# Stacked attentions: the row maxima's parts by GpSimd with queries on partitions, turned by a product, sent from SBUF to SBUF

## The chip, the cores and the metric

The kernel runs on one core of one Trainium2 chip. The metric is device time in microseconds of one execution. Engines: PE is TensorE, DVE is VectorE, ACT is ScalarE, POOL is GpSimd, SP is SyncE, which here only issues DMAs.

## The reference, cut to what matters

Eight stages work on x, 16 batches of 256 tokens by 256 features: four times an attention and then a feed-forward stage. Three of the attentions have 16 heads and run through the same function: L0 (masked, heads of 16), the one inside L0's feed-forward (L0f, latent, heads of 8, followed by a router) and L2 (rope, heads of 16). For each batch and head

```python
scores = q @ k.T * scale            # 256 queries x 256 keys
attn = softmax(scores + mask)       # over the keys
out = attn @ v
```

and in L0f, behind the attention, `probs = softmax(mla_out @ router_w + router_b)` and its two largest entries.

## The kernel before

`stacked_attention` computes a batch of 16 heads on TensorE with the scores once as rows (queries on partitions, `scores`) and once turned (keys on partitions, `turned_scores`). From the first VectorE takes each query's maximum, negated, into `nmax` (`row_max`). The second is what goes through the exponential, and there the maximum must be subtracted along the free axis. This is done inside the product: f32 values are split into three bf16 parts (`split_step`), the parts of Q and K are stacked on partitions in `qs` and `ks` (rows 0 to 95), and three more rows, M0 = 96 to 98, hold the three parts of the negated maxima in `qs` against ones in `ks`.

The parts of Q and K go from SBUF to DRAM and back to be stacked (`store_parts`, `load_stack`). The row maxima, called tops, are brought from queries on partitions to heads on partitions in two groups of 8 heads (g = 0 and 1): TensorE transposes them into the bank `epi` (`turn_tops`), ScalarE copies them to `mrow` (8 x 256, `copy_tops`), GpSimd splits them (`split_tops`), SyncE stores them to DRAM and loads them to `qs` (`store_tops`, `load_tops`).

The order of work is written out by hand. One `body` per engine handles a step of the pipeline: in slot h (0 to 15) TensorE does the turned scores of head h + 1 of batch c, the scores of head h of batch c + 1, and by slot number the value products (`pv`), the turning back, the projections of batch c + 2 (`pro_fill`, slots in `pro_at`) and the epilogue of batch c - 1 (`epi_fill`, slots in `epi_at`). Group 0 of batch c + 1 is turned in slot 8, group 1 of batch c in slot 0. Turned scores of head 0 and 8 wait for the tops' DMA, scores of head 0 for the stacks' DMA. Queues: SyncE issues every DMA in program order and stands at each wait; its body was

```python
store_tops(1, batch(i, k)); load_tops(1, batch(i, k))
stream(batch(i, k + 3))
store_parts("k", batch(i, k + 2)); load_stack("k", batch(i, k + 2))
store_tops(0, batch(i, k + 1)); load_tops(0, batch(i, k + 1))
store_parts("q", batch(i, k + 2)); load_stack("q", batch(i, k + 2))
```

GpSimd's body is `split_tops(1)`, the split of K, in L0 alone the split of Q too (elsewhere VectorE splits Q in the slots of `split_slots`), `split_tops(0)`, the two operations for the norm's `rstd`, and the bias. The epilogue of L0f has six jobs, of which the third computes the router's logits; VectorE then routes (`route`) and the fourth job turns the result, `comb`.

Of the kernel before, what the change touches and what calls it, by code (L numbers as in the profile page):

```python
# [22 lines left out]
P = 128  # L23
# [2105 lines left out]
def stacked_attention(nc, keep, S, dram, cfg):  # L2129
# [13 lines left out]
    M0 = 96  # L2143
# [7 lines left out]
    with ExitStack() as ctx:  # L2151
# [11 lines left out]
        mrow, mleft, mpart = sb("mrow", [8, SEQ]), sb("mleft", [8, SEQ]), sb("mpart", [8, 3, SEQ], BF16)  # L2163
# [11 lines left out]
        tops_dram = dram["top_parts"]  # L2175
# [42 lines left out]
        with nc.Block() as block:  # L2218
            @block.sync
            def _(sp):  # L2220
# [32 lines left out]
                def store_tops(g, b):  # L2253
                    n, rnd, buf = b

                    sp.wait_ge(S["tops_split"], 2 * n + g + 1)
                    sp.dma_start(tops_dram[buf, g].rearrange("r h s -> h r s"), mpart[:, :, :]
                                 ).then_inc(S["tops_stored"], 16)

                def load_tops(g, b):  # L2260
                    n, rnd, buf = b
                    sp.wait_ge(S["tops_stored"], 16 * (2 * n + g + 1))
                    sp.dma_start(qs[buf][M0:M0 + 3, 8 * g:8 * g + 8, :], tops_dram[buf, g]
                                 ).then_inc(S["tops_in"][buf], 16)

                def body(i, k, a, p, e):
                    store_tops(1, batch(i, k))
                    load_tops(1, batch(i, k))
# [7 lines left out]
                    if a:  # L2276
                        store_tops(0, batch(i, k + 1))
                        load_tops(0, batch(i, k + 1))
                    if p:
                        store_parts("q", batch(i, k + 2))  # L2280
                        load_stack("q", batch(i, k + 2))
# [13 lines left out]
                store_tops(0, batch(0, 0))  # L2295
                load_tops(0, batch(0, 0))
# [5 lines left out]
            def _(pool):  # L2302
# [12 lines left out]
                def split_tops(g, n):  # L2315
                    pool.wait_ge(S["tops_copied"], 2 * n + g + 1)

                    wait(pool, S["tops_stored"], 16 * (2 * n + g))
                    for r in range(4):
                        split_step(r, pool, add, mrow[:, :], mleft[:, :], [mpart[:, i, :] for i in range(3)],  # L2320
                                   S["tops_link"], 3 * (2 * n + g), S["tops_split"])

                def body(i, k, a, p, e):
                    c = 3 * i + k
                    split_tops(1, c)
# [4 lines left out]
                    if a:  # L2330
                        split_tops(0, c + 1)
# [32 lines left out]
                split_tops(0, 0)  # L2364
# [5 lines left out]
            def _(dve):  # L2370
# [99 lines left out]
                for b in range(3):  # L2470
                    nc.vector.memset(v[b][:, :, :, HD:HD + 1], 1.0)
                    ins = nc.vector.memset(v[b][:, :, :, HD + 1:VW], 0.0)
                ins.then_inc(S["setup"], 1)
# [22 lines left out]
            def _(act):  # L2496
# [20 lines left out]
                def copy_tops(g, n):  # L2517
                    act.wait_ge(S["tops_filled"], 2 * n + g + 1)
                    wait(act, S["tops_split"], 2 * n + g)
                    nc.scalar.copy(mrow[:, :], epi[0:8, 0:SEQ]).then_inc(S["tops_copied"], 1)  # L2520
# [14 lines left out]
                def body(i, k, a, p, e):  # L2535
                    c = 3 * i + k
                    for h in range(16):
# [3 lines left out]
                        if h == 0:  # L2541
                            copy_tops(1, c)
# [7 lines left out]
                        if h == 8 and a:  # L2550
# [21 lines left out]
            def _(pe):  # L2572
# [14 lines left out]
                def turned_scores(h, b):  # L2587

                    n, rnd, buf = b
                    if h % 8 == 0:  # L2590
                        pe.wait_ge(S["tops_in"][buf], 16 * (2 * rnd + h // 8 + 1))
# [36 lines left out]
                def turn_tops(g, b):  # L2628
                    n, rnd, buf = b
                    pe.wait_ge(S["row_max"], 16 * n + 8 * (g + 1))  # L2630
# [7 lines left out]
                    for t in range(QT):  # L2638
                        mm = nc.tensor.transpose(epi[0:8, t * P:(t + 1) * P], nmax[buf][:, t, 8 * g:8 * g + 8],
                                                 keep["ident"][:, :])  # L2640
# [20 lines left out]
                def body(i, k, a, p, e):  # L2661
                    c = 3 * i + k
                    for h in range(16):
# [8 lines left out]
                        if h == 0:  # L2672
# [8 lines left out]
                        if h == 8 and a:  # L2681
# [16 lines left out]
                for h in range(16):  # L2698
                    scores(h, batch(0, 0))
                    if h == 8:  # L2700
# [549 lines left out]
```

## Time and profile before

| | us |
|---|---|
| median of 3 runs | 5709.54 (5709.49 to 5710.92) |
| the profiled execution | 5698.16 |
| its span, first to last instruction | 5696.4 |
| PE busy in the span | 4216.9 (74%) |
| DVE busy | 2973.5 (52%) |
| ACT busy | 2062.2 (36%) |
| POOL busy | 1517.3 (27%) |

The shares are averages over eight stages with different limits. Of the three stages that the change touches, L0 lies from the start to about 580 us, L0f from there to about 1190, L2 from about 3330 to 3950. A step of the loop, one batch, takes some 31 us in L0 and L0f and 34 in L2.

### The profile page before, as it was taken

The page shows a single profiled execution, that of the slowest core. Times are in us where ns is not written, and L with a number is a line of the kernel's source. Part 1 is how long each engine was busy: PE and PEld are TensorE (multiplying, and loading weights), DVE is VectorE, ACT ScalarE, POOL GpSimd, SP SyncE. Part 2 cuts the span into 40 slices and gives each one's busy share as a digit, 9 for nine tenths or more (in the row PEclk, how much of TensorE's full clock was granted, in tenths as well). Part 3 has the DMA queues.
Part 4 walks back from the last instruction along what each step waited for, and adds up shares of the span by engine and source line. Part 5 has one row for each costly group of instructions (what it writes and reads, how often), then busy time and mean ns, then how long its engine had stood idle before and what let it go on. Part 6 is the DMA issues. An engine that isn't in the chain of part 4 may idle for free. (4 is left out here: it accounts for less than half of the span.)

```text
span 5696.4 us, 85095 instructions
## 1 busy us (share of the span) xinstructions
PE 4216.9 (74%) x24860; PEld 2912.5 (51%) x24861; DVE 2973.5 (52%) x8540; ACT 2062.2 (36%) x4644; POOL 1517.3 (27%) x1650
## 2 busy tenths in 40 slices
PE   4777388836946999997555827777979999995706
PEld 2554155514734777775435715554646666663305
DVE  4665367722443555555662246664216556555586
ACT  2667034311213555553111203333114444442371
POOL 5554423231031000001774533332100000000061
PEclk7999589868978999998777969998989999997958
DMA  4443322231125000000105943332000000001001
GB/s 108 88 84 66 94 52 49 47 114 64 64 75 185 5 6 6 4 4 23 55 5 150 250 116 76 76 75 53 0 26 5 6 4 6 6 0 46 0 0 59
DMA packets 216213, 306.33 MB, mean 54 GB/s; under 512 B 36983, under 2 KB 173007, under 8 KB 207794
## 3 DMA queue, kind: packets, MB, share of 16 engines
q1 hardware_dynamic: 177970, 258.19, 17.2%
q0 software_dynamic: 27648, 36.18, 2.6%
q10 hardware_dynamic: 10368, 9.44, 0.5%
q8 instruction: 80, 1.31, 0.1%
q14 instruction: 147, 1.20, 0.1%
HBM read 192.44 MB, written 140.12 MB: 58 GB/s over the span
## 5 line engine op out<-in xcount | busy, mean ns | idle before, releaser
L481 DVE TENSOR_REDUCE L1nmax<-L1score 128x2 f32<-128x512 f32 x256 | 174.7, 683 | 237.7 <-PE L1score L376 237.7
L1746 POOL DMA_INDIRECT x_slots<-L1fh,L1fslot_of x256 | 255.0, 996 | 79.4 <-issue 79.1
L1047 DVE TENSOR_REDUCE L3nmax<-L3score 128x1 f32<-128x512 f32 x256 | 173.9, 680 | 163.8 <-PE L3score L373 163.8
L314 ACT COPY L3pT<-L3ptp 128x512 f32<-128x512 f32 x256 | 150.1, 586 | 281.2 <-PE L3ptp L389 281.0
L1632 PE MATMUL L3fb<-L3fdownT,x 128*128 128x256 f32 x384 | 87.6, 389 | 215.6 <-DVE x L1600 215.2
L1055 ACT ACTIVATE L1prob<-L1score,L1nmax 128x256 f32<-128x256 f32 x512 | 239.3, 478 | 13.0 <-DVE L1nmax L481 8.4
L155 POOL TENSOR_TENSOR L3rstd<-L3mv,eps 128x2 f32<-128x2 f32 x48 | 9.4, 195 | 843.7 <-DVE L3mv L188 843.7
L2407 DVE CUSTOM_DVE_ANT_0 L0masked<-L0score,L0maskrows 128x256 f32<-128x256 f32 x512 | 192.4, 420 | 68.2 <-issue 65.5
L155 POOL TENSOR_TENSOR L1rstd<-L1mv,eps 128x2 f32<-128x2 f32 x32 | 6.2, 194 | 792.8 <-DVE L1mv L188 792.8
L2412 DVE TENSOR_REDUCE L0fnmax<-L0fscore 128x2 f32<-128x512 f32 x256 | 171.5, 684 | 87.8 <-PE L0fscore L2582 86.5
L2503 ACT ACTIVATE L0fprobT<-L0ftscore 128x512 f32<-128x512 f32 x256 | 147.4, 599 | 193.2 <-PE L0ftscore L2599 192.4
L489 PE MATMUL L1work<-L1stream,L1wkv 128*128 128x256 f32 x512 | 123.4, 385 | 124.2 <-DMA L1stream<-in_ctxT 121.9
L2503 ACT ACTIVATE L2probT<-L2tscore 128x512 f32<-128x512 f32 x256 | 145.2, 595 | 161.2 <-PE L2tscore L2599 161.1
L314 ACT COPY L1pT<-L1ptp 128x512 f32<-128x512 f32 x256 | 150.0, 586 | 145.9 <-PE L1ptp L389 130.6
L2412 DVE TENSOR_REDUCE L2nmax<-L2score 128x2 f32<-128x512 f32 x256 | 171.7, 684 | 47.3 <-PE L2score L2582 45.9
L1632 PEld LDWEIGHTS L3fb<-L3fdownT,x 128*128 128x128 f32 x384 | 73.2, 194 | 230.4 <-DVE x L1600 218.1
L1052 ACT ACTIVATE L3prob<-L3score,L3nmax 128x512 f32<-128x512 f32 x256 | 177.1, 692 | 25.3 <-DVE L3nmax L1047 23.6
L389 PE MATMUL L1ptp<-ident,L1prob 128*128 128x128 f32 x1024 | 167.6, 286 | 10.2 <-ACT L1pT L314 7.3
L784 DVE COPY moe0mT<-moe0tp 128x256 f32<-128x256 f32 x72 | 30.5, 424 | 273.6 <-PE moe0tp L712 273.6
L389 PE MATMUL L3ptp<-ident,L3prob 128*128 128x128 f32 x1024 | 168.0, 287 | 7.1 <-DVE L3prob L215 5.6
L215 DVE TENSOR_SCALAR L1prob<-L1prob,L1rden 128x256 f32<-128x256 f32 x512 | 167.8, 370 | 9.1
L389 PEld LDWEIGHTS L3ptp<-ident,L3prob 128*128 128x128 f32 x1024 | 107.2, 141 | 126.7 <-issue 98.6
(516 smaller groups left out, 11635.7 us busy)
## 6 DMA issues: line engine op xcount, KB each, us to landing
L1fwgu<-in_L1fwgu SPq DMA_DIRECT2D x64, 384.0 KB, 3.6
L0ks<-k_parts SPq DMA_DIRECT2D x96, 128.0 KB
L1fwd<-in_L1fwd SPq DMA_DIRECT2D x64, 192.0 KB, 3.9
L2ks<-k_parts SPq DMA_DIRECT2D x96, 128.0 KB
x_slots<-L1empty SPq DMA_DIRECT2D x8, 1344.0 KB, 15.2
L1fxs<-x_slots SPq DMA_DIRECT2D x64, 168.0 KB, 4.3
m_slots<-L0fnothing SPq DMA_DIRECT2D x9, 1024.0 KB, 11.2
moe0rows<-m_slots SPq DMA_DIRECT2D x72, 128.0 KB, 2.0
```

The source lines that it names most:

```text
L215: ins = nc.vector.tensor_scalar(prob[h % 4][:, t * n:(t + 1) * n], prob[h % 4][:, t * n:(t + 1) * n], rden[:, p, t:t + 1], None, ALU.mult)
L314: nc.scalar.copy(pT[p][:, :, :].rearrange("p a b -> p (a b)"), ptp[:, :]).then_inc(S["pT_copied"], 1)
L389: mm = nc.tensor.transpose(ptp[:, to * P:(to + 1) * P], prob[p][:, k * P:(k + 1) * P], keep["ident"][:, :])
L481: return nc.vector.tensor_reduce(nmax[:, p, :], bank[:, :].rearrange("p (t k) -> p t k", t=QT), AX.X, ALU.max, negate=True)
L1047: return nc.vector.tensor_reduce(nmax[:, p, 0:1], bank[:, :], AX.X, ALU.max, negate=True)
L1052: return nc.scalar.activation(prob[:, :], bank[:, :], ACT.Exp, bias=nmax[:, p, 0:1], accum_out=sums[:, p, 0:1])
L1055: ins = nc.scalar.activation(prob[:, t * SEQ:(t + 1) * SEQ], bank[:, t * SEQ:(t + 1) * SEQ], ACT.Exp, bias=nmax[:, p, t:t + 1], accum_out= ...
L1632: mm = nc.tensor.matmul(yp[q % 2][:, 0:D], oq[q % 2][:, k * P:(k + 1) * P], wT["down"][:, k, :], start=(k == 0), stop=(k == FT - 1))
L1746: nc.gpsimd.indirect_dma_start(dram["x_slots"], bass.IndirectOffsetOnAxis(slot_of[par][:, t, k:k + 1], 0), h[par][:, t, :], None, bounds_c ...
L2407: ins = nc.vector.tensor_tensor_reduce(mask["masked"][h % 2][:, at], score[h % 2][:, at], mask["rows"][:, at], -1.0, FAR, ALU.add, ALU.min ...
L2412: nc.vector.tensor_reduce(nmax[buf][:, :, h], score[h % 2][:, :].rearrange("p (t k) -> p t k", t=QT), AX.X, ALU.max, negate=True).then_inc ...
L2503: nc.scalar.activation(probT[h % (2 * G)][:, :], tscore[h % 2][:, :], ACT.Exp).then_inc(S["exp"], 1)
```

## The change

GpSimd splits the maxima straight from `nmax`, 128 partitions by 2 x 8 elements, into `mpart`, whose 32 columns hold three parts of 8 heads and 8 zeros. TensorE turns these with a bf16 product against an identity, 32 rows at partitions 96 to 127 of `epi`; ScalarE copies them as bf16 to `mrows`; SyncE sends each part, 8 partitions by 256, to one partition of `qs` with a DMA from SBUF to SBUF. Nothing of the tops goes to DRAM. The turns move by one slot, from 0 to 1 and from 8 to 9, on TensorE and ScalarE. On SyncE the store of Q's parts now stands ahead of the tops of group 0, and the load of Q behind them. In L0f the first three epilogue jobs move from slots 9, 10 and 11 to 10, 11 and 12.

```diff
-        mrow, mleft, mpart = sb("mrow", [8, SEQ]), sb("mleft", [8, SEQ]), sb("mpart", [8, 3, SEQ], BF16)
+        mleft, mpart = sb("mleft", [P, QT, 8]), sb("mpart", [P, QT, 32], BF16)
+        mrows, identb = [sb(f"mrows{i}", [P, SEQ], BF16) for i in range(2)], sb("identb", [P, P], BF16)
...
-                def store_tops(g, b):
-                    n, rnd, buf = b
-
-                    sp.wait_ge(S["tops_split"], 2 * n + g + 1)
-                    sp.dma_start(tops_dram[buf, g].rearrange("r h s -> h r s"), mpart[:, :, :]
-                                 ).then_inc(S["tops_stored"], 16)
-
-                def load_tops(g, b):
-                    n, rnd, buf = b
-                    sp.wait_ge(S["tops_stored"], 16 * (2 * n + g + 1))
-                    sp.dma_start(qs[buf][M0:M0 + 3, 8 * g:8 * g + 8, :], tops_dram[buf, g]
-                                 ).then_inc(S["tops_in"][buf], 16)
+                def send_tops(g, b):
+                    n, rnd, buf = b
+
+                    sp.wait_ge(S["tops_copied"], 2 * n + g + 1)
+                    for r in range(3):
+                        sp.dma_start(qs[buf][M0 + r:M0 + r + 1, 8 * g:8 * g + 8, :],
+                                     mrows[g][M0 + 8 * r:M0 + 8 * r + 8, :]).then_inc(S["tops_in"][buf], 16)
 
                 def body(i, k, a, p, e):
-                    store_tops(1, batch(i, k))
-                    load_tops(1, batch(i, k))
+                    send_tops(1, batch(i, k))
                     if k + 3 < BATCH:
                         stream(batch(i, k + 3))
...
                         store_parts("k", batch(i, k + 2))
                         load_stack("k", batch(i, k + 2))
-                    if a:
-                        store_tops(0, batch(i, k + 1))
-                        load_tops(0, batch(i, k + 1))
                     if p:
                         store_parts("q", batch(i, k + 2))
+                    if a:
+                        send_tops(0, batch(i, k + 1))
+                    if p:
                         load_stack("q", batch(i, k + 2))
...
-                def split_tops(g, n):
-                    pool.wait_ge(S["tops_copied"], 2 * n + g + 1)
-
-                    wait(pool, S["tops_stored"], 16 * (2 * n + g))
-                    for r in range(4):
-                        split_step(r, pool, add, mrow[:, :], mleft[:, :], [mpart[:, i, :] for i in range(3)],
-                                   S["tops_link"], 3 * (2 * n + g), S["tops_split"])
+                def split_tops(g, b):
+                    n, rnd, buf = b
+                    count = 4 * (2 * n + g)
+                    none = zeros[:, 0:QT * 8].rearrange("p (t h) -> p t h", t=QT)
+                    top = nmax[buf][:, :, 8 * g:8 * g + 8]
+
+                    pool.wait_ge(S["row_max"], 16 * n + 8 * g + 8)
+                    wait(pool, S["tops_filled"], 2 * n + g)
+                    nc.gpsimd.tensor_tensor(mpart[:, :, 0:8], top, none, ALU.add).then_inc(S["tops_link"], 1)
+                    pool.wait_ge(S["tops_link"], count + 1)
+                    nc.gpsimd.tensor_tensor(mleft[:, :, :], top, mpart[:, :, 0:8], ALU.subtract
+                                            ).then_inc(S["tops_link"], 1)
+                    pool.wait_ge(S["tops_link"], count + 2)
+                    nc.gpsimd.tensor_tensor(mpart[:, :, 8:16], mleft[:, :, :], none, ALU.add).then_inc(S["tops_link"], 1)
+                    pool.wait_ge(S["tops_link"], count + 3)
+                    nc.gpsimd.tensor_tensor(mpart[:, :, 16:24], mleft[:, :, :], mpart[:, :, 8:16], ALU.subtract
+                                            ).then_inc(S["tops_link"], 1)
...
-                    wait(act, S["tops_split"], 2 * n + g)
-                    nc.scalar.copy(mrow[:, :], epi[0:8, 0:SEQ]).then_inc(S["tops_copied"], 1)
+                    nc.scalar.copy(mrows[g][M0:M0 + 32, :], epi[M0:M0 + 32, 0:SEQ]).then_inc(S["tops_copied"], 1)
...
-                        pe.wait_ge(S["tops_in"][buf], 16 * (2 * rnd + h // 8 + 1))
+                        pe.wait_ge(S["tops_in"][buf], 48 * (2 * rnd + h // 8 + 1))
...
-                    pe.wait_ge(S["row_max"], 16 * n + 8 * (g + 1))
+                    pe.wait_ge(S["tops_link"], 4 * (2 * n + g + 1))
...
-                        mm = nc.tensor.transpose(epi[0:8, t * P:(t + 1) * P], nmax[buf][:, t, 8 * g:8 * g + 8],
-                                                 keep["ident"][:, :])
+                        mm = nc.tensor.matmul(epi[M0:M0 + 32, t * P:(t + 1) * P], mpart[:, t, :], identb[:, :],
+                                              start=True, stop=True)
...
-                        if h == 0:
+                        if h == 1:
                             turn_tops(1, batch(i, k))
...
-                        if h == 8 and a:
+                        if h == 9 and a:
                             turn_tops(0, batch(i, k + 1))
...
-                                              epi_at=spread([9, 10, 11, 13, 14, 15])))
+                                              epi_at=spread([10, 11, 12, 13, 14, 15])))
```

`copy_tops` moves from slots 0 and 8 to 1 and 9 in the same way, and in the setup VectorE clears `mpart` and makes `identb`, one small instruction each.

What SyncE issues in L0 between the load of a batch's K and the load of its Q, before (in brackets what an instruction waits for):

```order
L2249 DMA L0ks<-k_parts 16x4096 x5
L2257 DMA top_parts<-L0mpart 8x3x256 [waits tops_split]
L2263 DMA L0qs<-top_parts 3x2048 [waits tops_stored]
L2238 DMA q_parts<-L0qpart 128x512 [waits q_split]
L2238 DMA q_parts<-L0qpart 128x512 x2
L2249 DMA L0qs<-q_parts 48x4096 [waits q_stored]
```

The same place of the changed kernel:

```order
L2249 DMA L0ks<-k_parts 16x4096 x5
L2238 DMA q_parts<-L0qpart 128x512 [waits q_split]
L2238 DMA q_parts<-L0qpart 128x512 x2
L2258 DMA L0qs<-L0mrows 1x8x256 [waits tops_copied]
L2258 DMA L0qs<-L0mrows 1x8x256 x2
L2249 DMA L0qs<-q_parts 48x4096 [waits q_stored]
```

Q's store no longer stands behind the tops; Q's load still does.

What TensorE does in L0f from slot 8 to the turning of `comb` in slot 13, before. `L0fepi` takes the tops (from `L0fnmax`) and then the epilogue's jobs, from `L0fo`, `L0foT` and `L0frouter`:

```order
L2639 MATMUL L0fepi<-ident,L0fnmax 8x128 x2
L2599 MATMUL L0ftscore<-L0fqs,L0fks 128x256 x2
L2582 MATMUL L0fscore<-L0fks,L0fqs 128x256 x2
L2614 MATMUL L0fpvp<-L0fprobT,L0fv 32x256 x8
L2938 MATMUL L0fepi<-ident,L0fo 128x128 x2
L2599 MATMUL L0ftscore<-L0fqs,L0fks 128x256 x2
L2582 MATMUL L0fscore<-L0fks,L0fqs 128x256 x2
L2942 MATMUL L0fepi<-L0foT,L0fwo 128x256 x2
L2599 MATMUL L0ftscore<-L0fqs,L0fks 128x256 x2
L2582 MATMUL L0fscore<-L0fks,L0fqs 128x256 x2
L2624 MATMUL L0fback<-ident,L0fraw 128x128 x2
L2948 MATMUL L0fepi<-L0frouter,L0fmT 128x8 x2
```

And from slot 9 on in the changed kernel:

```order
L2617 MATMUL L0fpvp<-L0fprobT,L0fv 32x256 x8
L2642 MATMUL L0fepi<-L0fidentb,L0fmpart 32x128 x2
L2602 MATMUL L0ftscore<-L0fqs,L0fks 128x256 x2
L2585 MATMUL L0fscore<-L0fks,L0fqs 128x256 x2
L2941 MATMUL L0fepi<-ident,L0fo 128x128 x2
L2602 MATMUL L0ftscore<-L0fqs,L0fks 128x256 x2
L2585 MATMUL L0fscore<-L0fks,L0fqs 128x256 x2
L2627 MATMUL L0fback<-ident,L0fraw 128x128 x2
L2945 MATMUL L0fepi<-L0foT,L0fwo 128x256 x2
L2602 MATMUL L0ftscore<-L0fqs,L0fks 128x256 x2
L2585 MATMUL L0fscore<-L0fks,L0fqs 128x256 x2
L2951 MATMUL L0fepi<-L0frouter,L0fmT 128x8 x2
```

The turn follows the value product, and each of the three jobs stands one pair of scores later. Before, two slots' scores lay between the logits and the turning of `comb`; now one does.

## Rows read from the trace of the kernel before

**Rows 1.** Waits of TensorE in L0, 75 to 560 us: total us, times, longest.
```profile
PE L0tscore L2599 <- ACT L0tscore L2509: 56.2, 85, 1.4
PE L0score L2582 <- DMA L0qs<-q_parts: 51.7, 14, 5.6
```
**Rows 2.** Waits of TensorE in L2, 3400 to 3935 us.
```profile
PE L2score L2582 <- DMA L2qs<-q_parts: 66.5, 14, 6.5
```
**Rows 3.** Waits of TensorE in L0f, 650 to 1160 us.
```profile
PE L0fepi L2953 <- DVE scratch L3006: 23.3, 14, 2.2
```
**Rows 4.** Timeline of SyncE, one turn of L0: start, us, what, idle before.
```profile
268.43 2.63 SPq L2249 DMA_DIRECT2D L0ks<-k_parts  x6
275.89 0.28 SPq L2257 DMA_DIRECT2D top_parts<-L0mpart  x1
277.29 0.24 SPq L2263 DMA_DIRECT2D L0qs<-top_parts  x1
277.58 1.31 SPq L2238 DMA_DIRECT2D q_parts<-L0qpart  x3
280.28 1.45 SPq L2249 DMA_DIRECT2D L0qs<-q_parts  x3
```
**Rows 5.** Timeline of TensorE and VectorE in the same turn.
```profile
271.92 0.38 PE L2639 MATMUL L0epi<-ident,L0nmax 128*8 128x128 f32 x2
...
272.67 1.07 PE L2614 MATMUL L0pvp<-L0probT,L0v 128*32 128x256 f32 x16
...
283.15 0.39 PE L2599 MATMUL L0tscore<-L0qs,L0ks 128*128 128x256 bf16 x2 [0.43 <-ACT L0tscore L2509]
...
285.38 1.56 DVE L2391 TENSOR_SCALAR L0h<-x,L0mv,L0rstd 128x256 f32 x2
...
286.74 0.39 PE L2582 MATMUL L0score<-L0ks,L0qs 96*128 96x256 bf16 x2 [3.19 <-DMA L0qs<-q_parts]
```
**Rows 6.** Timeline of GpSimd in the same turn.
```profile
271.28 1.16 POOL L2188 TENSOR_TENSOR L0qpart<-L0qleft,L0qpart 128x512 bf16<-128x512 f32 x1
272.86 0.72 POOL L2183 TENSOR_TENSOR L0mpart<-L0mrow,L0zeros 8x256 bf16<-8x256 f32 x1 [0.43 <-ACT L0mrow L2520]
...
284.26 0.20 POOL L2307 TENSOR_TENSOR L0rstd<-L0mv,eps 128x2 f32<-128x2 f32 x1 [8.40 <-DVE L0mv L2383]
```
**Rows 7.** Windows: busy time by engine, then granted clock, DMA share, GB/s.
```profile
269.00:274.00 5.00, 4.78 (x42) 3.48 (x43) 4.02 (x24) 4.08 (x9) 4.33 (x5) 1.00 1.00 157
274.00:276.00 2.00, 1.47 (x13) 1.14 (x12) 1.10 (x7) 1.94 (x5) 1.70 (x3) 1.00 0.06 8
...
286.70:291.00 4.30, 4.26 (x15) 2.99 (x16) 1.44 (x7) 1.44 (x3) 2.74 (x4) 0.61 0.01 2
```
**Rows 8.** Timeline of SyncE at the head of L0.
```profile
55.07 2.65 SPq L2249 DMA_DIRECT2D L0ks<-k_parts  x6
57.77 1.40 SPq L2238 DMA_DIRECT2D q_parts<-L0qpart  x3
63.17 1.25 SPq L2249 DMA_DIRECT2D L0qs<-q_parts  x3
```
**Rows 9.** Timeline of all engines in L2, 3724 to 3727 us.
```profile
3725.68 0.68 DVE L2188 TENSOR_TENSOR L2qpart<-L2qleft,L2qpart 128x512 bf16<-128x512 f32 x1
...
3726.13 0.24 SPq L2263 DMA_DIRECT2D L2qs<-top_parts  x1
...
3726.41 0.82 SPq L2238 DMA_DIRECT2D q_parts<-L2qpart  x2
```
**Rows 10.** Timeline of VectorE and TensorE in L0f, at the comb.
```profile
907.91 0.69 DVE L2412 TENSOR_REDUCE L0fnmax<-L0fscore 128x2 f32<-128x512 f32 x1
907.96 0.38 PE L2953 MATMUL L0fepi<-ident,L0fcomb 128*8 128x128 f32 x2 [2.16 <-DVE scratch L3006]
```
**Rows 11.** Timeline of SyncE at the head of L0f.
```profile
695.55 0.30 SPq L2257 DMA_DIRECT2D top_parts<-L0fmpart  x1
699.66 0.23 SPq L2263 DMA_DIRECT2D L0fqs<-top_parts  x1
```

More of the change, by code:

```diff
@@ L2174, in stacked_attention @@
         parts_dram = {n: dram[f"{n}_parts{HD}"] for n in "qk"}
-        tops_dram = dram["top_parts"]
         bufs = dict(sb=sb, pro=pro, epi=epi, o=o, v=v, whole=whole)
@@ L2294, in _ @@
                         load_stack(which, batch(0, k))
-                store_tops(0, batch(0, 0))
-                load_tops(0, batch(0, 0))
+                send_tops(0, batch(0, 0))
                 iterations(sp, body)
@@ L2313, in split_ready @@
                         split_matrix(r, pool, add, which, n)
-                def split_tops(g, n):
-                    pool.wait_ge(S["tops_copied"], 2 * n + g + 1)
-                    wait(pool, S["tops_stored"], 16 * (2 * n + g))
-                    for r in range(4):
-                        split_step(r, pool, add, mrow[:, :], mleft[:, :], [mpart[:, i, :] for i in range(3)],
-                                   S["tops_link"], 3 * (2 * n + g), S["tops_split"])
+                def split_tops(g, b):
[14 more added lines that the diff above has]
+                                            ).then_inc(S["tops_link"], 1)
                 def body(i, k, a, p, e):
                     c = 3 * i + k
-                    split_tops(1, c)
+                    split_tops(1, batch(i, k))
                     if p:
@@ L2330, in body @@
                     if a:
-                        split_tops(0, c + 1)
+                        split_tops(0, batch(i, k + 1))
                     if k + 3 < BATCH:
@@ L2363, in _ @@
                 rstds(2)
-                split_tops(0, 0)
+                split_tops(0, batch(0, 0))
                 if fns.get("bias"):
@@ L2471, in _ @@
                     nc.vector.memset(v[b][:, :, :, HD:HD + 1], 1.0)
-                    ins = nc.vector.memset(v[b][:, :, :, HD + 1:VW], 0.0)
-                ins.then_inc(S["setup"], 1)
+                    nc.vector.memset(v[b][:, :, :, HD + 1:VW], 0.0)
+                nc.vector.memset(mpart[:, :, :], 0.0)
+                nc.vector.tensor_copy(identb[:, :], keep["ident"][:, :]).then_inc(S["setup"], 1)
                 dve.wait_ge(S["weights"], 16 * len(fns["weights"]))
@@ L2671, in body @@
                             pv(NG - 1, batch(i, k - 1))
-                        if h == 0:
+                        if h == 1:
                             turn_tops(1, batch(i, k))
@@ L2680, in body @@
                                 pro_fill(j, batch(i, k + 2))
-                        if h == 8 and a:
+                        if h == 9 and a:
                             turn_tops(0, batch(i, k + 1))
@@ L2699, in _ @@
                     scores(h, batch(0, 0))
-                    if h == 8:
+                    if h == 9:
                         turn_tops(0, batch(0, 0))
@@ L3240 @@
             dram[f"{n}_parts{dim}"] = nc.dram_tensor(f"{n}_parts{dim}", [3, 3, dim, 16, SEQ], BF16, kind="Internal").ap()
-    dram["top_parts"] = nc.dram_tensor("top_parts", [3, 2, 3, 8, SEQ], BF16, kind="Internal").ap()
     for n in ("m_slots", "m_results"):
```

## The prediction

> **What bounds the kernel now.** The change touches only the three stacked attentions, so I read each of their stages apart: the list of waits cut to the stretch of one stage, TensorE's lines first, because TensorE's program order carries the steps from one batch to the next. In the masked stage (L0) the largest single wait of the scores is for the stacked queries' DMA: 51.7 us in 14 places [rows 1]. The other large one, 56.2 us, is for ScalarE, which writes the exponentials and the seeds: inside a batch the heads run at ScalarE's pace. In the rope stage (L2) the same DMA costs 66.5 us in 14 places [rows 2]. In the latent stage (L0f) TensorE hardly waits for it; there the wait in all 14 batches is for VectorE's routing, 23.3 us [rows 3].
>
> The next view is SyncE's row of the timeline over one turn of L0's loop, to see why the queries come late [rows 4]. K is loaded from 268.43. Then SyncE stands until the parts of the row maxima ("tops") are split, stores them at 275.89, waits for the landing, loads them at 277.29, and only then stores Q's parts (277.58), waits again, and loads Q (280.28). TensorE has nothing left to do from 283.15 + 0.39 = 283.54 and takes up the next batch's scores at 286.74, after 3.19 us [rows 5]. GpSimd shows that Q's parts were ready long before: its last step ends at 271.28 + 1.16 = 272.44 [rows 6]. So Q waited 5.1 us on SyncE behind the tops, which are not urgent.
>
> **The change, part by part.** *SyncE's order.* Q's store now stands ahead of the tops. It cannot simply start 5.1 us earlier and land 5.1 us earlier, since K's load still fills the queue: the DMA share is 1.00 from 269 to 274 and 0.06 in the 2 us behind it [rows 7]. How a Q store behaves behind a K load is seen at the head of L0: K load issued at 55.07, Q store at 57.77, landed when its load is issued at 63.17, so 8.10 us after K's load was issued [rows 8]. Applied to the turn above: 268.43 + 8.10 = 276.5 for Q's landing instead of 280.28, 3.7 us earlier. The load itself takes 286.74 - 280.28 = 6.5 us, so Q is there at 283.1, and TensorE is free at 283.5: this wait goes, with 0.4 us to spare. I take the whole 51.7 us of [rows 1] as the gross gain of L0, and not more, since beyond it TensorE has its own work.
>
> *GpSimd's split.* Before, four operations on 8 partitions by 256 elements, 0.72, 0.66, 0.72 and 0.66 us, after ScalarE's copy: from 272.86 to the store at 275.89. Now four on 128 by 16. No row has this shape. From below it is the 128x2 operation at 0.20 us, from above the 128x512 one at 1.16 [rows 6]. The time goes with the elements along a partition (8x256 at 0.72 stands between), so I take 0.25; with the 0.09 us between two linked operations that is 4 x 0.34 = 1.4 us. It starts where Q's split ends, 272.5, since GpSimd does K, Q and tops in this order in L0, and ends at 273.9.
>
> *TensorE and ScalarE.* The new wait is TensorE's: its turning product waits for GpSimd, one head later. Behind it on TensorE stand all later heads. In the turn above slot 9 has a value product that ends at 272.67 + 1.07 = 273.74 [rows 5], so GpSimd's 273.9 costs 0.1 to 0.2 us. The copy follows at about 274.2; the turn was issued at 271.92 before [rows 5], so ScalarE gets it some 2 us later, of which one exponential and one seed, now ahead of the copy, fill the larger part. I estimate the loss at 0.7 us. As it sets the pace of the heads, I let 0.8 us per batch through: 14 x 0.8 = 11 us. The second turn of a batch (slot 1 instead of 0) has cover: GpSimd is done with it before TensorE has finished the K projection and the value product. L0: 51.7 - 11 = 41 us, and 1 to 2 us at its head, where the tops' way through DRAM stands before the first turned scores. I take 42.
>
> *SBUF to SBUF.* Three DMAs of 4 KB in place of a store and a load. The tops' store took 1.4 us to its load [rows 4]. I give three issues at 0.24 to 0.28 us and one landing of 1.4 to 2, so they end before the turned scores want them (L0: some 277.5 against 282.3). They stand ahead of Q's load on SyncE but finish while Q's store is under way.
>
> *L2.* There Q is split by VectorE, and its last operation ends at 3725.68 + 0.68 = 3726.36; the tops were loaded at 3726.13 and Q's store followed at 3726.41 [rows 9]. The tops were not what held it: only 0.05 us is to be had here, and some 0.2 more because the first turn no longer stands before the last projection on TensorE. Bounds: 0 and 0.5 us per batch. 14 x 0.3 = 4, and 2 at the head: 6 us of the 66.5.
>
> *L0f.* Its first epilogue job moves from slot 9 to 10, the next two from 10 and 11 to 11 and 12, the fourth stays at 13. The route now starts one head later and still must end before the comb is turned. TensorE turns the comb at 907.96, after 2.16 us of waiting for it [rows 10]. The head put ahead of it delays the logits by about 0.6 to 0.8 us. In return one of the two row maxima that VectorE had to do between the route and the comb's copy (0.69 us at 907.91) is now done before it. Net +0.1 to +0.3 per batch, 3 us. At the head, the tops were stored at 695.55 and landed only at 699.66, behind Q's load; one of the two passes, 1.7 us, goes [rows 11], and batch 2 had to wait for Q behind the tops as in L0, 2 us. L0f: 0, with 10 us either way.
>
> **Sum.** 42 + 6 + 0 = 48 us. The profiled execution took 5698.2 us (span 5696.4) and would become 5650; the median of the runs is 11.4 above it, 5709.5, and would become 5661.
>
> **A rule against the rows: TensorE's clock.** After the wait of 3.19 us the granted clock is 0.61 in the stretch from 286.7 to 291.0, so a good part of it at the lower of the two levels, 1.2 GHz; from 269 to 274 it was 1.00 [rows 7]. The loss is about 4.3 x 0.39 = 1.7 us per batch. In the Trainium skill, "TensorE: Matmul & The Clock Gate", section "HAM oscillation — how this bites in real kernels", a wait for DMA in every tile makes the array start cold in every tile; by it, taking the wait away should return these 1.7 us as well. The row on VectorE speaks against that: it is busy with the normalised rows until 285.38 + 1.56 = 286.94 [rows 5] and must then take a row maximum before it copies K's projection, so the projection may end sooner and nothing follows sooner. I put nothing into the sum for it, and make it a rival.
>
> **The rivals.** *The clock comes back too:* 14 x 1.7 = 24 us more in L0, 5637. For it speaks the 0.61, against it VectorE's 286.94. Chance 0.1. *Half eaten:* the DMA chain K load, Q store, Q load has only 0.4 us to spare, and the turn meets GpSimd within 0.2 us; if either is late by 1.5 us per batch, L0 gives 20 and the total is 25: 5685. Chance 0.18. *Nothing to be measured:* the K load delays Q's store by all that the order gains, so it lands at 280 as before; 5705 to 5715. The head of L0 speaks against it. Chance 0.07. *Slower:* GpSimd's small operations are not small. At 1.16 us each the split would take 5 us, and in L0f and L2, where TensorE gets to its turn about 1.6 us after the row maximum is there, every turn would wait 3.4 us. It decides from about 0.45 us per operation: then 2.2 us, 0.7 late in each of 96 turns, 67 us, more than the 48; 5730. For it speaks that no row has a 128x16 operation and that 8 of 16 elements are strided, against it that 0.20 and 0.72 lie around it. Chance 0.1. The forecast itself, 30 to 65 us saved: 0.55.
>
> **How the numbers follow.** 0.2% is 11 us, about what a measurement of this kernel can tell from no change. Faster: 0.55 + 0.1 + 0.18 = 0.83; same 0.07; slower 0.10. The range for 8 in 10 goes from 5633 (the clock's case) to 5698 (the half-eaten one with L0f's 10 us against it); the likeliest case alone is 5645 to 5680.
>
> **What would show it.** SyncE's Q store in L0 within 0.1 us of GpSimd's last Q step, landing about 8.1 us after K's load; TensorE's wait for the stacked queries in L0 under 10 us, in L2 still above 60; the four small GpSimd operations at 0.2 to 0.3 us; TensorE's wait for them under 0.3 us in L0; a batch of L0 at 28 to 28.5 us instead of 30.8; in L0f 30.7 to 31 as before. The prediction is wrong if the split's operations cost over 0.45 us, if Q's landing does not move, or if L0f's wait for the route grows by more than 1 us a batch.

## The result and the profile after

| kernel | median us | ratio to before, 95% interval |
|---|---|---|
| before | 5709.51 | |
| changed | 5659.72 (5658.27 to 5660.19) | 0.9915 [0.9899, 0.9931] |
| changed, in a second set of runs | 5655.93, before there 5702.44 | 0.9915 [0.9901, 0.9928] |

By the ratio the change saves 48 us, and the changed kernel's 5660 us stand against a forecast of 5661. It did not save them where the forecast put them. The table gives, from each kernel's profile, the time from the first scores of a stage's batch 0 to those of its batch 15. Medians of before differ from one set of runs to the next (5702 to 5710), so I compare ratios.

| kernel | median | ratio | L0 | L0f | L2 |
|---|---|---|---|---|---|
| before | 5709.5 | 1 | 458.4 | 481.0 | 510.0 |
| changed | 5659.7 | 0.9915 | 428.4 | 477.5 | 512.6 |
| changed, second profile | 5655.9 | 0.9915 | 427.1 | 477.7 | 509.2 |
| e1 changed, old order on SyncE | 5647.8 | 0.9899 | 429.0 | 478.3 | 494.2 |
| e2 before, new order on SyncE | 5672.7 | 0.9942 | 426.4 | 478.2 | 517.4 |
| e3 changed, L2's sends behind Q's load | 5654.7 | 0.9909 | 430.3 | 474.7 | 506.9 |
| e4 changed, old epilogue slots in L0f | 5659.7 | 0.9924 | 423.1 | 480.3 | 510.0 |
| e5 changed, turns at slots 0 and 8 | 5811.8 | 1.0189 | 493.3 | 505.0 | 568.5 |
| e6 changed, L0's norm early | 5632.8 | 0.9870 | 398.9 | 478.3 | 510.2 |
| e7 before, L0's norm early | 5705.2 | 1.0000 | 457.5 | 481.2 | 511.0 |
| e8 = e6, old order in L2 | 5618.8 | 0.9838 | 403.6 | 477.4 | 498.0 |
| e9 = e6, old order everywhere | 5650.4 | 0.9893 | 428.2 | 477.1 | 498.4 |
| e10 changed, L2's sends by ScalarE | 5649.2 | 0.9888 | 422.0 | 478.0 | 494.4 |
| e11 = e2, turns at slots 1 and 9 | 5762.5 | 1.0091 | 489.5 | 488.7 | 519.3 |

The stage columns come from one profiled execution each. The two of the changed kernel differ by 1.3 us in L0, 0.2 in L0f and 3.4 in L2, so a difference of 3 us in L2 says nothing.

The profiled executions took 5698.2 us before and 5659.7 after, 38.5 us apart; the one of before lies 11 us under its median. Of these 38.5 the stage L0 gives 30.0, L0f gives 3.5, and L2 takes 2.6; the other 7.6 lie outside, mostly between batch 15 of L0f and batch 0 of L2. That stretch holds only unchanged stages, the routed experts among them, and it took from 2261 to 2281 us over these kernels. I count those 7.6 as spread and not as a gain.

The waits of TensorE after the change: in L0 from 75 to 530 us, in L2 from 3361, in L0f from 620 (engine, tile and line, who released it: total us, times, longest).

```profile
PE L0tscore L2602 <- ACT L0tscore L2513: 66.3, 89, 1.4
PE L0pro L508 <- DVE scratch L2847: 11.4, 11, 2.8
PE L0score L2585 <- DMA L0qs<-q_parts: 9.6, 6, 3.6
...
PE L0epi L2642 <- POOL L0mpart L2323: 5.5, 10, 0.7
```
```profile
PE L2score L2585 <- DMA L2qs<-q_parts: 68.7, 14, 5.4
```
```profile
PE L0fepi L2956 <- DVE scratch L3009: 43.5, 14, 3.2
```

Against [rows 1] L0's wait for Q fell from 51.7 to 9.6. But the wait for ScalarE grew by 10.1, and two waits are new or nearly so: 11.4 for VectorE, ahead of the transposes of the normalised rows (L508; 0.3 before), and 5.5 for GpSimd's split. In L2 the wait for Q has not become smaller [rows 2], in L0f the wait for the route has nearly doubled [rows 3].

The waits are not all of it. These are the windows from the first scores of batch 0 to those of batch 15 of L0, before and then after (columns as in [rows 7]):

```profile
75.03:533.47 458.44, 341.31 (x2530) 226.66 (x2528) 286.28 (x1575) 292.11 (x561) 249.79 (x274) 0.91 0.42 87
74.32:502.73 428.41, 331.41 (x2529) 220.22 (x2528) 284.06 (x1575) 296.33 (x563) 196.19 (x278) 0.93 0.46 92
```

TensorE's idle time fell from 117.1 to 97.0 us, by 20.1. Its busy time, for the same instructions, fell by 9.9, with the granted clock up from 0.91 to 0.93. Together these are the 30.0 us.

SyncE's rows in a turn of L0, against [rows 4], and GpSimd's split in it, against [rows 6]:

```profile
280.74 2.64 SPq L2249 DMA_DIRECT2D L0ks<-k_parts  x6
285.91 1.30 SPq L2238 DMA_DIRECT2D q_parts<-L0qpart  x3
287.72 2.02 SPq L2258 DMA_DIRECT2D L0qs<-L0mrows  x3
289.79 1.36 SPq L2249 DMA_DIRECT2D L0qs<-q_parts  x3
```
```profile
284.72 1.16 POOL L2188 TENSOR_TENSOR L0qpart<-L0qleft,L0qpart 128x512 bf16<-128x512 f32 x1
285.84 0.22 POOL L2316 TENSOR_TENSOR L0mpart<-L0nmax,L0zeros 128x16 bf16<-128x16 f32 x1
...
286.73 0.22 POOL L2323 TENSOR_TENSOR L0mpart<-L0mleft,L0mpart 128x16 bf16<-128x16 f32 x1
```

Q's store goes out at 285.91, 0.03 us after Q's last step (284.72 + 1.16 = 285.88), and a small operation takes 0.22 us: both as forecast. The three sends hold SyncE for 2.02 us, 0.67 each, where I had given 0.24 to 0.28.

### The profile page after: what moved, and what is told of

Its sections match the earlier page's. It is cut to its first block and busy times, and to the rows that moved or that the text cites. A ratio compares the mean times of both kernels' runs of the same rounds, so it can differ in the third digit from the quotient of the medians.

```text
span 5657.7 us, 85098 instructions
## 1 busy us (share of the span) xinstructions
PE 4198.1 (74%) x24860; PEld 2902.2 (51%) x24861; DVE 2975.7 (53%) x8546; ACT 2063.5 (36%) x4644; POOL 1335.9 (24%) x1650
## 5 line engine op out<-in xcount | busy, mean ns | idle before, releaser
L2585 PE MATMUL L2score<-L2ks,L2qs 96*128 96x256 bf16 x512 | 106.3, 293 | 93.1 <-DMA L2qs<-q_parts 68.7
L389 PE MATMUL L3ptp<-ident,L3prob 128*128 128x128 f32 x1024 | 168.5, 287 | 6.7 <-DVE L3prob L215 5.2
```

Of the source, the lines that this page charges most:

```text
L389: mm = nc.tensor.transpose(ptp[:, to * P:(to + 1) * P], prob[p][:, k * P:(k + 1) * P], keep["ident"][:, :])
```

## The experiments

**Is it the order or the way?** The first three runs ask which half of the change works. `again` is the changed kernel itself.

> The changed kernel a second time, as the level for the other kernels of this set and to see which numbers of one profile repeat. By what its first profile shows, the masked stage (L0) gave 29 us, the latent one (L0f) and what lies between it and the rope stage (L2) 10, and L2 nothing. If that is so, 5658 to 5662 us comes again, and the heads 0 to 3 of a batch in L0 take again 10 us where the granted clock is 1.00 and 12.8 to 14.6 where it is about 0.77. If the low clock belongs to fixed places of the program, it is in batches 6, 7, 10, 11 and 12 again; if it is chance, in others.

It came back with the same ratio, and with L0 at 427.1. The low clock stood in batches 2, 3, 6, 7, 9, 10, 11 and 13 here and in 2, 5, 6, 7, 10, 11 and 12 in the first profile, so only in part at fixed places: 2, 6, 7, 10 and 11 are in both.

```diff
 # e1, from the changed kernel
+                    if a:
+                        send_tops(0, batch(i, k + 1))
                     if p:
                         store_parts("q", batch(i, k + 2))
-                    if a:
-                        send_tops(0, batch(i, k + 1))
...
 # e2, from the kernel before
+                    if p:
+                        store_parts("q", batch(i, k + 2))
                     if a:
                         store_tops(0, batch(i, k + 1))
                         load_tops(0, batch(i, k + 1))
                     if p:
-                        store_parts("q", batch(i, k + 2))
                         load_stack("q", batch(i, k + 2))
```

> The changed kernel, but on SyncE the tops of the first eight heads are sent ahead of Q's store again, as before the change. Theory A (the order on SyncE is what took the wait for Q away): Q's store in L0 goes out some 3.8 us later (after the sends, at 289.7 in place of 285.9 in the turn of batch 7), its load follows late, and TensorE waits again 2 to 3 us for Q in each of 14 batches: 30 to 40 us slower than the changed kernel, 5690 to 5700. Theory B (what helped is that the tops no longer pass through DRAM, the order alone is worth little): within 10 us of the changed kernel, 5655 to 5670.

> The kernel before, with nothing changed but SyncE's order: Q's store ahead of the tops' store and load, Q's load behind them. Theory A: Q's landing in memory moves forward, but its load now stands behind the tops' trip through DRAM, whose load waits for a landing; in the turn shown Q's load would be issued at about 277.6 instead of 280.3, so 2.7 of the wait of 3.7 us go, and no turn is moved by a slot: 25 to 38 us faster than before, 5672 to 5685. If the tops' store lands late behind Q's store (in the head of L0f it took 4.1 us), only 10 to 15 us. Theory B (the order is worth little): within 5 us of before.

e1 took 0.9899 [0.9884, 0.9914], e2 0.9942 [0.9929, 0.9956]. Theory A, on which the prediction rests, falls for e1: with the old order the kernel is not slower, L0 takes the same (429.0 and 428.4) and L2 is 15 to 18 us faster. Theory A holds for e2: with the way through DRAM kept, the order gives 32 us in L0. So in L0 either half of the change gives the whole, and both together no more than one. TensorE still waits 29.5 us for Q in e1 and 24.0 in e2, against 9.6 in the changed kernel, and all three take the same time. That is not the picture of a wait of 51.7 us that is taken away; something else caps the gain.

The cap is seen when one turn is laid beside the same turn of the other kernel. First the changed kernel, VectorE and TensorE:

```profile
324.33 0.42 DVE L2410 CUSTOM_DVE_ANT_0 L0masked<-L0score,L0maskrows 128x256 f32<-128x256 f32 x1
...
325.01 0.75 DVE L2381 BATCH_NORM_STATS2 L0st<-x 128x6 f32 x2
...
327.24 1.56 DVE L2394 TENSOR_SCALAR L0h<-x,L0mv,L0rstd 128x256 f32 x2
...
329.42 0.86 DVE L2841 TENSOR_SCALAR L0kwhole<-L0pro,L0bk 128x256 f32<-128x256 f32 x2
```
```profile
325.63 0.39 PE L2585 MATMUL L0score<-L0ks,L0qs 96*128 96x256 bf16 x2 [0.22 <-DMA L0qs<-q_parts]
...
329.53 0.29 PE L2642 MATMUL L0epi<-L0identb,L0mpart 128*32 128x128 bf16 x2 [0.27 <-POOL L0mpart L2323]
330.54 0.65 PE L508 MATMUL L0pro<-ident,L0h 128*128 128x128 f32 x4 [0.73 <-DVE scratch L2847]
```

Then e1:

```profile
415.46 0.42 DVE L2409 CUSTOM_DVE_ANT_0 L0masked<-L0score,L0maskrows 128x256 f32<-128x256 f32 x1
...
420.56 0.87 DVE L2840 TENSOR_SCALAR L0kwhole<-L0pro,L0bk 128x256 f32<-128x256 f32 x2
```
```profile
418.19 0.39 PE L2584 MATMUL L0score<-L0ks,L0qs 96*128 96x256 bf16 x2 [1.64 <-DMA L0qs<-q_parts]
...
421.85 0.66 PE L508 MATMUL L0pro<-ident,L0h 128*128 128x128 f32 x4
```

In both kernels VectorE has no gap from the next to last row maximum to the copy of K's projection: 324.33 to 329.42 is 5.09 us, 415.46 to 420.56 is 5.10. TensorE's scores come 1.30 us after the start of this chain in the changed kernel and 2.73 in e1, so 1.43 us earlier; its L508 comes after 6.21 and 6.39, so only 0.18 earlier. Of the other 1.25 us, 1.00 has become the waits of 0.27 and 0.73. In this pair of turns a wait for Q of 1.64 us costs next to nothing, because VectorE's chain runs beside it. I call this theory C.

Over the whole of L0 the clock has a part in the tie too. e1 is idle for 100.9 us and busy for 328.1, the changed kernel 97.0 and 331.4: what e1 loses by waiting, 3.9 us, it gets back by a granted clock of 0.95 against 0.93.

**Does one slot matter?**

e5 moves both turns one slot back, in TensorE's body as below and ScalarE's copies alike.

```diff
-                        if h == 1:
-                            turn_tops(1, batch(i, k))
+                        if h == 0:
+                            turn_tops(1, batch(i, k))
...
-                        if h == 9 and a:
-                            turn_tops(0, batch(i, k + 1))
+                        if h == 8 and a:
+                            turn_tops(0, batch(i, k + 1))
```

> The changed kernel, with both turns of the row maxima (and ScalarE's copies) one head earlier again, at slots 0 and 8 instead of 1 and 9. If the shift cost the 0.8 us per batch of L0 that the prediction charged for it, and GpSimd is early enough, 5 to 11 us faster than the changed kernel. If TensorE then gets to its turn before GpSimd has split the maxima (GpSimd is done some 1.3 us after the row maximum or after Q's split), it waits about 1 us in most of the 96 turns: 30 to 80 us slower. I expect the second, since in L0's turn of batch 7 GpSimd ended only 0.05 us ahead of TensorE's turn at slot 9.

1.0189 [1.0175, 1.0203]: 156 us slower than the changed kernel, where I had expected 30 to 80. GpSimd and TensorE in one turn:

```profile
534.77 0.70 POOL L2302 TENSOR_TENSOR L0rstd<-L0rstd,mhalf 128x2 f32<-128x2 f32 x1
535.43 1.26 POOL L531 TENSOR_TENSOR x<-x,L0bo 128x512 f32<-128x512 f32 x1
536.65 0.27 POOL L2316 TENSOR_TENSOR L0mpart<-L0nmax,L0zeros 128x16 bf16<-128x16 f32 x1
```
```profile
537.89 0.39 PE L2642 MATMUL L0epi<-L0identb,L0mpart 128*32 128x128 bf16 x2 [3.77 <-POOL L0mpart L2323]
538.22 3.78 PE L489 MATMUL L0pro<-L0cT,L0wk 128*128 128x256 f32 x8
```

The split of group 1 stands on GpSimd behind the batch's rstd and bias (L531, 1.26 us), so TensorE waits 3.77 us. The turn of group 0 waits another 1.5 us in each batch. Then the K projection takes 3.78 us where it takes 1.96 at the granted clock of 1.00. e11 asks the reverse: it puts the new, later slots into e2.

> The kernel before with SyncE's order turned (5672.7 us) and, besides, both turns and ScalarE's copies one head later (slots 1 and 9), with the split and the way through DRAM as before. Prediction's term: one slot costs 0.8 us per batch of L0, so 10 to 20 us slower over the stages, 5680 to 5692, and heads 8 to 11 of a batch take about 0.5 us more (5.5 in place of 4.97). If the 0.5 us came from the new product and copy and not from the slot, these heads stay at 4.97; if the later first turn helps the rope stage as the prediction said, some of it comes back.

1.0091 [1.0076, 1.0107], 5762 us where 5680 to 5692 was expected. Heads 8 to 11 take 5.35 us in place of 4.97 (5.49 in the changed kernel), so 0.38 of the 0.5 us is the slot. But L0 is 63 us longer than in e2, and the wait for Q is 60.1 us again (24.0 in e2). The cause stands on GpSimd. In the old way its split of group 1 waits for the turn and the copy, and K's and Q's splits stand behind it. First e11, with the batch's first scores at 327.50, then e2, with them at 325.79:

```profile
334.56 0.72 POOL L2183 TENSOR_TENSOR L0mpart<-L0mrow,L0zeros 8x256 bf16<-8x256 f32 x1 [8.80 <-ACT L0mrow L2521]
337.52 1.26 POOL L2183 TENSOR_TENSOR L0kpart<-L0kwhole,L0zeros 128x512 bf16<-128x512 f32 x1
```
```profile
326.99 0.78 POOL L2183 TENSOR_TENSOR L0mpart<-L0mrow,L0zeros 8x256 bf16<-8x256 f32 x1
330.01 1.26 POOL L2183 TENSOR_TENSOR L0kpart<-L0kwhole,L0zeros 128x512 bf16<-128x512 f32 x1
```

K's split starts 10.0 us into the batch and not 4.2, and all that follows on SyncE comes as much later: Q's load is issued at 354.17, 26.7 us into the batch, and at 346.61, 20.8. In the new way the split stands ahead of the turn, so a later turn does not hold it up. The later slots are good for the new way only.

**Theory C.** The norm's statistics and rows are moved out of VectorE's chain to where it waits 2.27 us for the epilogue product, in the changed kernel (e6) and in the kernel before (e7).

```diff
-                            if h == 14:
+                            if h == (11 if name == "L0" else 14):
                                 norm(c + 3)
-                            if h == 15:
+                            if h == (12 if name == "L0" else 15):
                                 normed(c + 3)
```

> The changed kernel, with VectorE's statistics and normalised rows of L0 three heads earlier (slots 11 and 12 instead of 14 and 15), where VectorE waits 2.27 us for TensorE. Theory C (with Q there in time, it is VectorE's chain over the turn of a batch, the last row maxima, statistics, normalised rows, row maximum, copy of K's projection, 6.0 us without a gap, that holds TensorE at the next projection, 0.7 to 1.4 us, and GpSimd behind it that holds the turn 0.7 us): these waits go, 1.3 to 1.8 us a batch, 18 to 25 us faster than the changed kernel, 5631 to 5638. Theory D (what L0 did not give back went to the granted clock, which falls in about half of the batches): nothing changes, 5652 to 5658.

> The kernel before with the same edit as the one before it (norm three heads earlier in L0). Theory C says that there Q's wait of 3.7 us a batch covers VectorE's chain, which ended only 0.2 us behind the first scores: within 5 us of the kernel before. If VectorE's chain counted in both kernels in the same way, it would also be 15 to 25 us faster.

e6: 0.9870 [0.9855, 0.9886]. e7: 1.0000 [0.9990, 1.0010]. The same edit is worth 26 us (0.0045 of 5704) in the one and nothing in the other. So theory D, by which nothing would change, falls. But the clock has a part in the 26 as well: in L0, e6 has 17.6 us less idle time than the changed kernel, and TensorE does the same work in 11.9 us less, at a granted clock of 0.96 against 0.93. In the turn shown the chain is gone, VectorE now waits for the K projection, and neither the turn nor L508 waits (over all of L0 the wait at L508 falls from 11.4 to 3.9 us):

```profile
306.55 1.59 DVE L2394 TENSOR_SCALAR L0h<-x,L0mv,L0rstd 128x256 f32 x2 [0.41 <-POOL L0rstd L2302]
...
313.44 0.87 DVE L2841 TENSOR_SCALAR L0kwhole<-L0pro,L0bk 128x256 f32<-128x256 f32 x2 [0.37 <-PE L0pro L489]
```
```profile
314.68 0.27 PE L2642 MATMUL L0epi<-L0identb,L0mpart 128*32 128x128 bf16 x2
314.88 0.66 PE L508 MATMUL L0pro<-ident,L0h 128*128 128x128 f32 x4
```

e8 and e9 turn the question round: with the chain away, the order on SyncE must matter in L0.

> The changed kernel with two edits: the norm of L0 three heads earlier (5632.8 us alone), and in the rope stage (L2) alone the old order, the tops sent ahead of Q's store. By the stage times of the run with the old order everywhere, L2 gets 15 us faster: 5616 to 5622. If L2's 15 us were chance or came with something else of that run, 5628 to 5636.

> As the one before, but with the old order on SyncE in all three stages. Theory C says that the order made no difference in L0 because VectorE's chain covered a wait for Q of up to about 1.8 us; with the norm out of that chain the cover is gone, the wait for Q (29.5 us in L0 with the old order) counts in full, and this kernel is 18 to 28 us slower than the one before, 5636 to 5646. If the order was worth nothing in L0 for another reason, both take the same, 5616 to 5622.

e8 0.9838 [0.9823, 0.9853], e9 0.9893 [0.9878, 0.9908]: 32 us apart (18 to 28 expected), 25 of it in L0. There the waits of e9 have the line

```profile
PE L0score L2584 <- DMA L0qs<-q_parts: 28.3, 14, 4.7
```

against 5.4 us in 5 places in e8. The norm, worth 26 us in the new order, is worth nothing in the old one (e9 and e1). The order is worth nothing with the norm late and 25 with it early. Q and VectorE are two chains beside one another, and each hides the other. Of the 25 us in L0, 16.4 are TensorE's idle time and 8.0 its busy time (granted clock 0.95 in e8, 0.94 in e9).

**L2.** Why is the new order slower there? SyncE in the changed kernel, then in e1:

```profile
3686.68 1.31 SPq L2238 DMA_DIRECT2D q_parts<-L2qpart  x3
3688.12 2.02 SPq L2258 DMA_DIRECT2D L2qs<-L2mrows  x3
3690.18 1.36 SPq L2249 DMA_DIRECT2D L2qs<-q_parts  x3
```
```profile
3682.33 2.02 SPq L2258 DMA_DIRECT2D L2qs<-L2mrows  x3
3684.39 1.41 SPq L2238 DMA_DIRECT2D q_parts<-L2qpart  x3
3687.19 1.25 SPq L2249 DMA_DIRECT2D L2qs<-q_parts  x3
```

From Q's store to Q's load it is 3.50 us with the sends between them and 2.80 without: in the changed kernel the store has landed at 3689.37, and the load waits for the sends until 3690.14. At 0.70 us each, 14 batches make some 10 us. TensorE's idle time in the stage, 119.2 us in the changed kernel and 110.3 in e1, shows about as much. The rest of the 18 us is busy time, 393.5 and 383.9 us at a granted clock of 0.90 and 0.93. e3 puts the sends behind Q's load, e10 gives them to ScalarE.

```diff
 # e3, in SyncE's body
-        if a:
+        if a and name != "L2":
             send_tops(0, batch(i, k + 1))
         if p:
             load_stack("q", batch(i, k + 2))
+        if a and name == "L2":
+            send_tops(0, batch(i, k + 1))
...
 # e10, in ScalarE's copy_tops, and nothing of it on SyncE
+        if name == "L2":
+            act.wait_ge(S["tops_copied"], 2 * n + g + 1)
+            for r in range(3):
+                act.dma_start(qs[buf][M0 + r:M0 + r + 1, 8 * g:8 * g + 8, :],
+                              mrows[g][M0 + 8 * r:M0 + 8 * r + 8, :]).then_inc(S["tops_in"][buf], 16)
```

> The changed kernel, but in the rope stage (L2) alone SyncE sends the tops of the first eight heads behind Q's load instead of between Q's store and load. Theory A (in L2 the three sends, 2.02 us to issue, hold up Q's load, which is on the path since TensorE waits for Q there in each batch): Q's load goes out when its store has landed, 0.8 to 1.1 us earlier, 11 to 15 us faster than the changed kernel, as L2 was with the old order (494 us in place of 509 to 513 between its first and last batch): 5641 to 5646. Theory B (L2 was faster with the old order for another reason, for example that the sends do not share the DMA engines with Q's store): little or nothing, 5652 to 5658, since here the sends share them with Q's load.

> The changed kernel, but in the rope stage (L2) ScalarE's own queue issues the sends, right behind its copy, so that nothing stands between Q's store and load on SyncE. Theory A (the 2.02 us of issues on SyncE hold up Q's load): Q's load goes out as its store lands, L2 takes 494 to 498 us between its first and last batch in place of 507 to 513: 5641 to 5646, if ScalarE, which is idle in much of L2, loses nothing. If the sends slow Q's store in the DMA engines, or ScalarE's 2 us of issues get on the path: 5652 to 5662.

e10: 0.9888 [0.9873, 0.9903], L2 at 494.4, as theory A said. Not all went as it said: the wait for Q fell to 29.2 us, but a wait for ScalarE grew from 8.0 to 55.6, so here too one wait took the place of another. By the ratios, taking the sends out of Q's way in L2 is worth 9 us (e1), 15 (e10) and 18 (e8 against e6), where each ratio is known to about 8 us.

e3: 0.9909 [0.9895, 0.9922], L2 at 506.9, 2 to 6 us less than in the changed kernel, little more than the spread and not the 11 to 15 of theory A. The wait for Q is gone from its list, and this stands there:

```profile
PE L2tscore L2604 <- DMA L2qs<-L2mrows: 72.4, 14, 6.5
```

The small sends land only with Q's load, which was issued ahead of them. In one turn SyncE issues Q's load from 3681.76 and the sends from 3683.13; in the trace's DMA packets the sends' 24 packets of 512 bytes start at 3686.61 and end with the last of Q's load, at 3687.08. In e1, where nothing stands ahead of them, sends issued from 3682.33 on start to move at 3683.63. So the wait changed its name. The place for them is ahead of Q's store or on another engine's queue.

**L0f.**

```diff
-                                              epi_at=spread([10, 11, 12, 13, 14, 15])))
+                                              epi_at=spread([9, 10, 11, 13, 14, 15])))
```

> The changed kernel, with the epilogue jobs of the latent stage (L0f) at slots 9, 10, 11, 13, 14, 15 again, as before the change. TensorE's wait for the route had grown from 23.3 to 43.5 us in that stage, 1.4 us a batch. If this is on the path, L0f gets 14 to 20 us faster and the whole 5636 to 5642. If the wait only stands where TensorE would otherwise have waited for ScalarE or VectorE (the stage took 478 us with the jobs in either place), within 4 us of the changed kernel.

0.9924 [0.9910, 0.9938], L0f at 480.3 and not 477.5: nothing is to be had from the old slots, though the wait for the route is 19.5 us with them and 43.5 with the new ones (38.3 in the second profile). Of these 24.0 us, 7.3 come back as a longer wait for ScalarE's exponentials (L2602) and 6.8 as a new one for its copy of the tops (L2941). TensorE's idle time is only 8.9 us less, and its busy time is 11.7 more (granted clock 0.82 and 0.83). Why it is busy longer is not shown.

## Why the prediction was right, and where it was not

*The total* was right to 1 us by luck: L0 gave 30 of the 42 us, L2 none of its 6. What made up for them cannot be located: 3.5 us in L0f, the 7.6 us outside the stages, and the 10 us by which the ratio (48) stands above the difference of the two profiles. Only L0's 30 us are tied to a cause.

*The DMA chain of Q in L0:* right. Store within 0.03 us of the split, wait for Q 9.6 us where under 10 was forecast. In the turn shown Q's store landed at 289.27, 8.5 us after K's load was issued at 280.74, in place of 8.1. Q's load went out only at 289.79, since the three sends held SyncE until 287.72 + 2.02 = 289.74, and TensorE still did not wait.

*The step that failed* is "I take the whole 51.7 us of [rows 1] as the gross gain of L0". I asked how long TensorE waits and whether Q would be there in time, and not what would hold TensorE next. The row for it was in my own groups: VectorE's normalised rows until 286.94 [rows 5]. I used it against the rival of the clock and not against the main term. By the list of waits, 42.1 us went and 27.0 came (11.4 for VectorE, 5.5 for GpSimd, 10.1 for ScalarE), net 15 of the 20.1 us by which TensorE's idle time fell; e6 and e7 show that VectorE's part is real.

*The clock:* I gave its return nothing. It gave a third of L0's 30 us, the 9.9 us by which TensorE's busy time fell. Before, each of the thirteen batches 2 to 14 had a granted clock of 0.77 to 0.86 over its heads 0 to 3; after, six of the thirteen had 1.00, in e6 all but batch 7. What it is worth in one batch, two batches of e1 show, with much the same wait before them, 1.89 and 1.85 us (windows, columns as in [rows 7]):

```profile
302.20:310.96 8.76, 7.40 (x57) 5.60 (x58) 5.99 (x30) 4.55 (x9) 6.79 (x9) 1.00 0.11 32
330.49:340.85 10.36, 9.00 (x56) 6.33 (x57) 6.02 (x30) 4.55 (x9) 6.83 (x9) 0.84 0.11 26
```

In the first TensorE ran at 2.4 GHz throughout, in the second in part at 1.2. That is 1.6 us, as the prediction's 1.7. So the rival "the clock comes back too" had the right price for one batch, and its mechanism was at work, but 10 of its 24 us came.

In the kernel before, each of those thirteen batches with a lower clock stood behind a wait of 3.0 to 5.6 us. The section "HAM oscillation — how this bites in real kernels" of the Trainium skill's "TensorE: Matmul & The Clock Gate" has a kernel that waits for DMA in every tile and starts each tile cold. So far the trace agrees. In e1, behind waits of 1.6 to 2.2 us, six of eleven batches showed 1.00. That a batch without the wait keeps its clock was so in e6 (but for batch 7) and in the changed kernel only in part: of its eight batches without a wait for Q, 3, 4, 8 and 13 had 1.00 and 6, 7, 11 and 12 had not. The later stops by GpSimd and VectorE do not sort them, since they were 0.73 and 0.73 us in batch 8 and the same in batch 11. Why the one fell and the other not stays open.

*Slots:* the cost of the later turn on ScalarE's pace was 0.5 us per batch (heads 8 to 11) and not 0.8. "GpSimd is done with it before TensorE has finished" was wrong for group 1: I overlooked rstd and bias ahead of it on GpSimd, and TensorE waits 5.5 us in 10 turns, nine of them of group 1.

*GpSimd's small operations:* right, 0.22 us as the usual one in all three stages. The slower rival did not come, since they are small, but its mechanism is real: in e5, where TensorE has to wait for the split, up to 3.9 us, the kernel takes 156 us more.

*Sends:* wrong by 2.5 times, 0.67 us each. In L0 they lie beside Q's store, but for the last 0.5 us in the turn shown. In L2 "but finish while Q's store is under way" fails: they end 0.8 us behind its landing there, and L2 takes 15 to 18 us more than without them in Q's way (e1, e10). That is more than the 6 us forecast as gain.

*L0f:* 0 was forecast with 10 either way, 3.5 measured. The route's wait grew by 1.4 us a batch, which by the prediction's own last sentence would have made it wrong; it did not. By e4 this wait stands in part for others.

## What to carry to other kernels

A wait of the critical engine is worth only what it exceeds the next chain that runs beside it, and what clock comes back with it. So before pricing it in full, follow every other engine from the last common point to the same instruction, and do the same for the queue of the helper on which a new wait is put (here rstd and bias ahead of a split of 1.2 us). The list of waits does not show the clock; TensorE's busy time for the same work does (341 us before, 331 after, 320 in e6). A cheap way to find such a second chain is an edit that shortens it, run with and without the change: worth nothing before and 26 us after. The best kernel of these, e8, has the new way, the new order in L0 and L0f, the old one in L2, and the norm moved out of the turn.

## What the runs showed of the hardware

A DMA of 4 KB from 8 partitions of SBUF to one took SyncE 0.67 us to issue, against 0.24 for the load of all three parts from DRAM [rows 4], and against 0.42 to 0.45, on average, for one piece of a stack. Four linked operations of GpSimd on 128x16 took 1.1 us (285.84 to 286.95), those on 8x256 3.0.

In batches 7 and 10, where the loop over three batches goes round, VectorE starts on its first row maximum only after a pause, in the changed kernel at

```profile
270.53 0.06 DVE L2407 MEMSET L0masktick<- 128x1 f32 x1 [2.05 <-PE L0epi L2642]
```

though the scores were there at 265.20 + 0.39. Then TensorE waits 2.84 us at L508, and the windows behind it (columns as in [rows 7]) show the clock at the lower level, 1.2 GHz; the batch takes 32.2 us.

```profile
272.00:274.00 2.00, 1.61 (x8) 1.30 (x8) 1.01 (x7) 0.46 (x1) 1.62 (x2) 0.61 0.21 23
274.00:276.00 2.00, 1.05 (x6) 0.52 (x5) 0.77 (x5) 1.97 (x5) 1.92 (x2) 0.50 0.30 113
```

Before, the wait for Q lay over this pause. I take the pause for the cost of the jump, but no run tests that.
